# Attention-and-expert block on one core: GELU splits placed behind the gated values, squares ahead of two GELU pairs, up banks released by the GELU's read, other filler counts

**Profile.** One profiled execution on the slowest core, in us unless ns is written; L12 is line 12 of the kernel. 1 busy time (PEld: TensorE's weight loads), 2 busy tenths in 40 slices (PEclk: granted clock), 3 DMA queues, 4 the chain that ended last, 5 costly groups with the idle time before them and its releaser, 6 DMA issues. The chain is left out here.

```text
span 699.8 us, 12023 instructions
## 1 busy us (share of the span) xinstructions
PE 657.2 (94%) x4564; PEld 574.2 (82%) x4564; DVE 476.9 (68%) x1042; ACT 448.4 (64%) x810; POOL 193.0 (28%) x290
## 2 busy tenths in 40 slices
PE   8789999999899999999999999999998999899993
PEld 7468999576688898898898898898886788489993
DVE  6844400357979989989989989988999877510001
ACT  5224443079689899898899798897796243244440
POOL 6250111320033116216216216214233221500112
PEclk9979999999999999999999999999999999889998
DMA  8989960521011011021022022011011094207700
GB/s 271 335 280 326 357 211 23 160 86 61 31 61 50 27 46 63 15 76 56 22 76 76 1 75 76 1 46 46 1 46 46 14 375 170 65 12 248 255 23 26
DMA packets 53011, 74.10 MB, mean 106 GB/s; under 512 B 4775, under 2 KB 44796, under 8 KB 52953
## 3 DMA queue, kind: packets, MB, share of 16 engines
q1 hardware_dynamic: 48600, 59.84, 26.2%
q0 software_dynamic: 4352, 13.49, 5.4%
HBM read 58.26 MB, written 15.20 MB: 105 GB/s over the span
## 5 line engine op out<-in xcount | busy, mean ns | idle before, releaser
L1671 PE MATMUL bank<-zt_h,w_in_h 128*128 128x512 f32 x192 | 79.8, 416 | 3.5 <-DVE qg L1342 1.5
L992 PE MATMUL bank<-xdt,ring 128*128 128x160 f32 x512 | 77.2, 310 | 4.0 <-ACT hid L822 2.6
L992 PEld LDWEIGHTS bank<-xdt,ring 128*128 128x128 f32 x512 | 73.9, 198 | 6.0 <-ACT hid L822 3.3
L1671 PE MATMUL bank<-yt_h,w_h 128*128 128x256 f32 x256 | 73.6, 287 | 5.0 <-DVE yt_l L1452 2.7
L784 DVE SCALAR_TENSOR_TENSOR xo<-bank,gate,xg 128x256 f32<-128x256 f32 x20 | 9.3, 482 | 99.7 <-PE bank L1019 99.7
L1673 PE MATMUL bank<-zt_h,w_in_l 128*128 128x512 f32 x192 | 75.6, 394 | 0.0
L1672 PE MATMUL bank<-zt_l,w_in_h 128*128 128x512 f32 x192 | 75.6, 394 | 0.0
L1005 PE MATMUL bank<-hid,ring 128*128 128x160 f32 x512 | 72.8, 300 | 1.5 <-DVE idx_s L768 0.7
L1671 PE MATMUL bank<-w_h,ht_h 128*128 128x256 f32 x256 | 73.6, 288 | 0.0
L822 ACT ACTIVATE hid<-bank,b1t 128x160 f32<-128x160 f32 x128 | 50.2, 396 | 35.3 <-remote 9.7
L1005 PEld LDWEIGHTS bank<-hid,ring 128*128 128x128 f32 x512 | 70.4, 190 | 2.3 <-issue 2.3
(11 more groups left out here) (256 smaller groups left out, 1631.6 us busy)
## 6 DMA issues: line engine op xcount, KB each, us to landing
ring<-in_L_ffn_w SPq DMA_DIRECT2D x32, 1024.0 KB, 10.6
z_mid<-zb POOLq DMA_DIRECT2D x8, 512.0 KB, 3.4
zr<-z_mid SPq DMA_DIRECT2D x16, 256.0 KB, 2.8
xr<-x_mid SPq DMA_DIRECT2D x16, 256.0 KB, 3.6
out<-xq POOLq DMA_DIRECT2D x16, 256.0 KB, 4.3
zb<-x_mid SPq DMA_DIRECT2D x7, 512.0 KB, 4.5
xc<-in_L_attn_x SPq DMA_DIRECT2D x4, 512.0 KB, 4.6
ring<-in_L_attn_x SPq DMA_DIRECT2D x4, 512.0 KB, 8.1
```

The costliest lines, as they stand in the source:

```text
L992: ins = T.matmul(bank[b][:, 0:CAP], w1_of(s)[:, k, m * P:(m + 1) * P], xdt[:, k, e * CAP:(e + 1) * CAP], start=k == 0, stop=k == KD - 1)
L1671: T.matmul(out, left[0], right[0], start=start, stop=False)
```

**Old kernel.**

| what | before |
|---|---|
| median of 3 runs | 702.8 us (702.68 to 703.57) |
| profiled execution, its own time | 701.53 us |
| span of the profile | 699.8 us |
| TensorE matmul busy | 657.2 us (94%) |
| VectorE busy | 476.9 us (68%) |
| ScalarE busy | 448.4 us (64%) |
| VectorE busy in 324 to 376 us, of 52 | 48.41 us |
| ScalarE busy in the same stretch | 46.83 us |
| first up matmul of the block shown below | at 355.85 us |

**Task.**

```python
q = x @ Wq; k = x @ Wk; v = x @ Wv; a = x @ Wa          # a: real and imaginary halves
a_c = sigmoid(abs(a_c)) * exp(1j * angle(a_c))
g = x @ Wg
y = q * scan(a_c, k * v)                                 # h[t] = a[t] * h[t-1] + kv[t]
y = (y * (g * sigmoid(g)) @ Wo).real
y = layer_norm(y + x, ln1_scale, ln1_bias)
h = gelu(y @ W1 + b1)
out = layer_norm(h @ W2 + b2 + y, ln2_scale, ln2_bias)
```

**Patch.** In five places of the list, which are walked seven times in all, `split` 4 goes behind `gated` 0 and so does `split` 5; `square` goes from behind `mix_stats` to ahead of `gelu` 6. The semaphore that frees an up bank is raised by the GELU's two reads of it and no longer by the copy behind them. The fillers ahead of the first output projection are 18 and no longer 11; of the later blocks but the last they are 2, and no longer 3 (block 1) or 5.

```diff
 STEPS = (
-    (-2, "up", 5), (-1, "turned_back", 0), (1, "z_norm", 0), (0, "fold", 2), (0, "load_quarter", 0),
-    (-1, "scan", 0), (0, "project", 3), (-1, "scan", 1), (-2, "gelu", 4), (-2, "gelu", 5), (-2, "split", 4),
-    (-1, "rotate", 0), (-2, "next_turn", 0), (0, "read", 3), (-1, "back", 0), (-2, "split", 5), (-2, "up", 6),
-    (0, "project", 4), (-2, "up", 7), (-1, "gated", 0), (0, "read", 4), (0, "fold", 4), (-1, "gated", 1),
+    (-2, "up", 5), (-1, "turned_back", 0), (1, "z_norm", 0), (0, "fold", 2), (0, "load_quarter", 0), (-1, "scan", 0),
+    (0, "project", 3), (-1, "scan", 1), (-2, "gelu", 4), (-2, "gelu", 5), (-1, "rotate", 0), (-2, "next_turn", 0),
...
+    (-2, "up", 5), (-1, "turned_back", 0), (1, "z_norm", 0), (0, "fold", 2), (0, "load_quarter", 0), (-1, "scan", 0),
+    (0, "project", 3), (-1, "scan", 1), (-2, "gelu", 4), (-2, "gelu", 5), (-1, "rotate", 0), (-2, "next_turn", 0),
+    (0, "read", 3), (-1, "back", 0), (-2, "up", 6), (0, "project", 4), (-2, "up", 7), (-1, "gated", 0),
+    (-2, "split", 4), (-2, "split", 5), (0, "read", 4), (0, "fold", 4), (-1, "gated", 1), (0, "square", 0),
+    (-2, "gelu", 7), (-2, "split", 7), (-1, "mix_stats", 0), (0, "read", 5), (0, "size", 0), (0, "root", 0),
+    (0, "denominator", 0), (-1, "mix_norm", 0), (0, "inverse", 0), (0, "fold", 5), (-1, "mix_turn", 0),
...
-        gelu_done = [sem(f"geluq_done{k}") for k in range(2)]
+        up_read, gelu_done = sem("up_read"), sem("geluq_done")
...
             def split(b, j):
-                v.wait_ge(gelu_done[m % 2], b.n * 4 + (2 * q + m // 2 + 1))
+                v.wait_ge(gelu_done, b.n * KF + j + 1)
...
             def gelu(b, j):
                 for t in range(2):
-                    ins = S.activation(hf[m % 2][:, t, :], upb[m % 2][:, t * QW:(t + 1) * QW],
-                                       ACT.Gelu_apprx_tanh, bias=b1_t[:, 2 * m + t:2 * m + t + 1])
-                    own.step(ins)
-                own.after()
-                S.activation(ht_h[:, 2 * m:2 * m + 2, :], hf[m % 2][:], ACT.Copy).then_inc(gelu_done[m % 2], 1)
+                    S.activation(hf[m % 2][:, t, :], upb[m % 2][:, t * QW:(t + 1) * QW], ACT.Gelu_apprx_tanh,
+                                 bias=b1_t[:, 2 * m + t:2 * m + t + 1]).then_inc(up_read, 1)
+                act.wait_ge(up_read, 2 * (b.n * KF + j + 1))
+                S.activation(ht_h[:, 2 * m:2 * m + 2, :], hf[m % 2][:], ACT.Copy).then_inc(gelu_done, 1)
...
             def wo(b, q):
-                    keep_busy(11, o_attn)
+                    keep_busy(18, o_attn)
                 wait(pe, o_attn_read, quarter_no)
                 if 0 < b.n < NB - 1 and q == 0:
-                    keep_busy(3 if b.n == 1 else 5, o_attn)
+                    keep_busy(2, o_attn)
...
             def up(b, j):
                 if b.n == 0 and j == KF // 2:
-                    pe.wait_ge(gelu_done[0], 2)
+                    pe.wait_ge(up_read, 2 * (KF // 2 - 1))
                     keep_busy(7, upb[0])
...
-                wait(pe, gelu_done[m % 2], b.n * 4 + (2 * q + m // 2))
+                wait(pe, up_read, 2 * (b.n * KF + j - 1))
```

More of the change, by code:

```diff
@@ L97 @@
+    (0, "project", 3), (-1, "scan", 1), (-2, "gelu", 4), (-2, "gelu", 5), (-1, "rotate", 0), (-2, "next_turn", 0),
+    (0, "read", 3), (-1, "back", 0), (-2, "up", 6), (0, "project", 4), (-2, "up", 7), (-1, "gated", 0),
+    (-2, "split", 4), (-2, "split", 5), (0, "read", 4), (0, "fold", 4), (-1, "gated", 1), (0, "square", 0),
     (-2, "gelu", 6), (-2, "logits", 0), (-1, "wo", 0), (0, "project", 5), (-2, "split", 6), (-2, "down", 1),
-    (-2, "gelu", 7), (-2, "split", 7), (-1, "mix_stats", 0), (0, "square", 0), (0, "read", 5), (0, "size", 0),
@@ new lines @@
+    (0, "denominator", 0), (-1, "mix_norm", 0), (0, "inverse", 0), (0, "fold", 5), (-1, "mix_turn", 0),
+    (0, "load_quarter", 1), (1, "z_turn", 0), (-2, "out_stats", 1), (-1, "wo", 1), (-1, "mix_split", 0),
+    (-1, "up", 0), (-1, "up", 1), (-2, "out_norm", 1), (1, "z_low", 0), (1, "project", 0), (0, "tangent", 0),
+    (0, "gate_half", 0), (0, "gate", 0), (-1, "gelu", 0), (-1, "gelu", 1), (-1, "split", 0), (-1, "split", 1),
+    (1, "read", 0), (-1, "up", 2), (-1, "up", 3), (0, "tangent", 1), (-1, "gelu", 2), (-1, "split", 2),
@@ L108 @@
+    (-1, "gelu", 3), (2, "z_stats", 0), (-1, "split", 3), (1, "project", 1), (-1, "mix_stats", 1), (0, "phase", 0),
+    (1, "read", 1), (0, "rounding", 0), (-2, "next_turn", 1), (-1, "down", 0), (1, "fold", 1), (-1, "mix_norm", 1),
+    (-1, "mix_turn", 1), (0, "turns", 0), (-1, "out_stats", 0), (-1, "mix_split", 1), (-2, "logits", 1),
+    (3, "load_z", 0), (1, "project", 2), (1, "read", 2), (-1, "out_norm", 0), (-1, "up", 4),
 )
@@ L112 @@
     (-5, "up", 5), (-4, "turned_back", 0), (-2, "z_norm", 0), (-3, "fold", 2), (-3, "load_quarter", 0),
[L113 to L117, removed]
+    (-4, "scan", 0), (-3, "project", 3), (-4, "scan", 1), (-5, "gelu", 4), (-5, "gelu", 5), (-4, "rotate", 0),
+    (-5, "next_turn", 0), (-3, "read", 3), (-4, "back", 0), (-5, "up", 6), (-3, "project", 4), (-5, "up", 7),
+    (-4, "gated", 0), (-5, "split", 4), (-5, "split", 5), (-3, "read", 4), (-3, "fold", 4), (-4, "gated", 1),
+    (-3, "square", 0), (-5, "gelu", 6), (-5, "logits", 0), (-4, "wo", 0), (-3, "project", 5), (-5, "split", 6),
+    (-5, "down", 1), (-5, "gelu", 7), (-5, "split", 7), (-4, "mix_stats", 0), (-3, "read", 5), (-3, "size", 0),
     (-3, "root", 0), (-3, "denominator", 0), (-4, "mix_norm", 0), (-3, "inverse", 0), (-3, "fold", 5),
@@ L122 @@
     (-4, "split", 1), (-2, "read", 0), (-4, "up", 2), (-4, "up", 3), (-3, "tangent", 1), (-4, "gelu", 2),
[L123 to L161, removed]
@@ L162 @@
-    (-1, "gelu", 3), (-1, "split", 3), (-1, "count", 0), (-1, "mix_stats", 1), (-1, "place", 0),
-    (-2, "next_turn", 1), (-1, "down", 0), (-1, "mix_norm", 1), (-1, "mix_turn", 1), (-1, "out_stats", 0),
-    (-1, "mix_split", 1), (-2, "logits", 1), (-1, "out_norm", 0), (-1, "busy", -7), (-1, "up", 4), (-1, "up", 5), (-1, "gelu", 4),
-    (-1, "gelu", 5), (-1, "split", 4), (-1, "next_turn", 0), (-1, "split", 5), (-1, "hot", 0), (-1, "up", 6),
-    (-1, "up", 7), (-1, "gelu", 6), (-1, "logits", 0), (-1, "split", 6), (-1, "down", 1), (-1, "list_tokens", 0),
@@ L167 @@
-    (-1, "busy", -7), (-1, "gelu", 7), (-1, "split", 7), (-1, "rows", 0), (-1, "out_stats", 1),
-    (-1, "out_norm", 1), (-1, "next_turn", 1), (-1, "logits", 1),
-    (-1, "list_rows", 0),
+    (-4, "split", 2), (-4, "gelu", 3), (-1, "z_stats", 0), (-4, "split", 3), (-2, "project", 1), (-4, "mix_stats", 1),
+    (-3, "phase", 0), (-2, "read", 1), (-3, "rounding", 0), (-5, "next_turn", 1), (-4, "down", 0), (-2, "fold", 1),
+    (-4, "mix_norm", 1), (-4, "mix_turn", 1), (-3, "turns", 0), (-4, "out_stats", 0), (-4, "mix_split", 1),
@@ new lines @@
+    (-5, "logits", 1), (-2, "project", 2), (-2, "read", 2), (-4, "out_norm", 0), (-4, "up", 4), (-4, "up", 5),
+    (-3, "turned_back", 0), (-1, "z_norm", 0), (-2, "fold", 2), (-2, "load_quarter", 0), (-3, "scan", 0),
+    (-2, "project", 3), (-3, "scan", 1), (-4, "gelu", 4), (-4, "gelu", 5), (-3, "rotate", 0), (-4, "next_turn", 0),
+    (-2, "read", 3), (-3, "back", 0), (-4, "up", 6), (-2, "project", 4), (-4, "up", 7), (-3, "gated", 0),
+    (-4, "split", 4), (-4, "split", 5), (-2, "read", 4), (-2, "fold", 4), (-3, "gated", 1), (-2, "square", 0),
@@ new lines @@
+    (-4, "gelu", 6), (-4, "logits", 0), (-3, "wo", 0), (-2, "project", 5), (-4, "split", 6), (-4, "down", 1),
+    (-4, "gelu", 7), (-4, "split", 7), (-3, "mix_stats", 0), (-2, "read", 5), (-2, "size", 0), (-2, "root", 0),
+    (-2, "denominator", 0), (-3, "mix_norm", 0), (-2, "inverse", 0), (-2, "fold", 5), (-3, "mix_turn", 0),
+    (-2, "load_quarter", 1), (-1, "z_turn", 0), (-4, "out_stats", 1), (-3, "wo", 1), (-3, "mix_split", 0),
+    (-3, "up", 0), (-3, "up", 1), (-4, "out_norm", 1), (-1, "z_low", 0), (-1, "project", 0), (-2, "tangent", 0),
@@ new lines @@
+    (-2, "gate_half", 0), (-2, "gate", 0), (-3, "gelu", 0), (-3, "gelu", 1), (-3, "split", 0), (-3, "split", 1),
+    (-1, "read", 0), (-3, "up", 2), (-3, "up", 3), (-2, "tangent", 1), (-3, "gelu", 2), (-3, "split", 2),
+    (-3, "gelu", 3), (-3, "split", 3), (-1, "project", 1), (-3, "mix_stats", 1), (-2, "phase", 0), (-1, "read", 1),
+    (-2, "rounding", 0), (-4, "next_turn", 1), (-3, "down", 0), (-1, "fold", 1), (-3, "mix_norm", 1),
+    (-3, "mix_turn", 1), (-2, "turns", 0), (-3, "out_stats", 0), (-3, "mix_split", 1), (-4, "logits", 1),
@@ new lines @@
+    (-1, "project", 2), (-1, "read", 2), (-3, "out_norm", 0), (-3, "up", 4), (-3, "up", 5), (-2, "turned_back", 0),
+    (-1, "fold", 2), (-1, "load_quarter", 0), (-2, "scan", 0), (-1, "project", 3), (-2, "scan", 1), (-3, "gelu", 4),
+    (-3, "gelu", 5), (-2, "rotate", 0), (-3, "next_turn", 0), (-1, "read", 3), (-2, "back", 0), (-3, "up", 6),
+    (-1, "project", 4), (-3, "up", 7), (-2, "gated", 0), (-3, "split", 4), (-3, "split", 5), (-1, "read", 4),
```

(26 more changed lines are left out.)

**Estimate beforehand.** The prediction took TensorE to bound the steady stretch, VectorE and ScalarE following closely. It summed 702.8 + 1.8 (six blocks) + 0.8 (last block) - 1.1 (bank release) = 704.3 us, 8 times in 10 between 699.3 and 707.3.

**Outcome.** New time over old: 1.0079, so slower.

| what | before | after |
|---|---|---|
| median, 20 runs each | 702.74 us (699.05 to 704.78) | 707.78 us (703.66 to 711.05) |
| ratio of after to before, 95% interval | | 1.0079 [1.0061, 1.0096] |
| profiled execution, its own time | 701.53 us | 707.61 us |
| span of the profile | 699.8 us | 705.9 us |
| TensorE / VectorE / ScalarE busy | 657.2 / 476.9 / 448.4 us | 653.8 / 478.0 / 446.3 us |

Of the names: kv at L1427 of the changed kernel (L1428 before) is the rotated sum, yo the gated values that the output projection reads, vn the sum with the residual and its statistics, yt_h and yt_l the high and low part of the up matmuls' input, t_c the denominators. A block's first quarter comes first, so its yt_l marks the block's place in time.

The account below looks back on a forecast made before the run.

Parts of the forecast that it names:

- the early projection is lost at the next up matmuls: Output projection of each block: begins about 0.8 us earlier, but that gain was expected to be lost at the next up matmuls.
- the shift of the statistics: VectorE behind the last GELU pairs' split: residual's statistics, squared sum and denominators move about 1.0 us back.
- a block grows by about 0.3 us: Each block: yt_l ends near 356.1 where it ended at 355.80, so about 0.3 us more; six blocks, 1.8 us.
- The step from yt_h to yt_l: End of the block's chain: ScalarE's copy into yt_h begins near 354.8 us and yt_l ends near 356.1 us.
- yo 1.2 us earlier: VectorE ahead of the output projection: two splits moved behind the gated values end yo 1.2 us earlier.
- the last block and the bank release together: Last block's chained splits, GELU and statistics: about 0.8 us lost; up banks' earlier release, at the ht_h waits: 1.1 us back.
- the 18 fillers: First block, ahead of the first output projection: the fillers fill a wait that is there already; no term in the sum.
- The rival: VectorE's down-matmul wait may absorb its delay, earlier projection keeps 0.6 us a block: 698.5 us; faster by over 0.2%: 0.32.

**Why the prediction was right on the cause and wrong on the size.**

Forecast was 704.3 us, between 699.3 and 707.3; the kernel takes 707.78 us, 0.79% more than before (ratio 1.0079, 95% interval 1.0061 to 1.0096).

**The main cause.** The last two GELU pairs of each block's second quarter start late, VectorE stands idle for 0.34 + 0.70 = 1.04 us at their splits, and the residual's statistics, the denominators, yt_h and yt_l follow behind. That chain sets a block's length: 51.87 us before, 52.94 us after, 5.25 us over five blocks of the two profiles. Each of the two moves holds the pairs back. The runs named here stood beside runs of the kernel before with a median of 701.07 us, to which their ratios are. The squares ahead of them wait for the rotated sum, and with the squares alone moved the kernel took 712.44 us (ratio 1.0163). The splits behind the gated values free the GELU's buffers late, and with the splits alone moved it took 707.59 us (1.0092). The prediction named the squares only. In the changed kernel they are what comes last, but by little: split 4 ends at 343.87 + 0.69 = 344.56 us, the squares at 344.33 + 0.61 = 344.94 us, and the pair starts at 344.86. With both undone and the fillers and the bank release kept it took 702.83 us (1.0023, interval 0.9995 to 1.0051), and with four buffers for the GELU's values in place of two, the splits left where the change puts them and the squares back, 701.82 us (1.0006, 0.9986 to 1.0025).

**Right: the early projection is lost at the next up matmuls.** The prediction had the output projection begin about 0.8 us earlier and the next up matmuls wait all the same. Counted from the yt_l before it, the projection begins at 344.19 - 307.39 = 36.80 us where it began at 341.50 - 303.93 = 37.57 us: 0.77 us earlier. TensorE's wait for yo (the gated values) fell from 5.1 to 2.1 us in all, and its wait for yt_l (the low part of the up matmuls' input) rose from 2.7 to 12.0 us. The kernel with four GELU buffers shows it most plainly: its projection starts early, with at most 0.26 us of wait in the steady blocks, no GELU of these blocks waits for a split, and it still only ties with the kernel before.

**Right: the shift of the statistics.** About 1.2 + 1.0 us was forecast between the rotated sum and the residual's sum. It grew from 343.54 - 338.91 = 4.63 us to 348.37 - 341.42 = 6.95 us, by 2.32 us. That yt_h would follow with an unchanged distance held too: 10.17 us before, 10.16 us after.

**Wrong: the size of the term "a block grows by about 0.3 us".** It grows by 1.07 us. In parts: from yt_l to the next rotated sum 0.96 us less, from there to the residual's sum 2.32 us more, from there to yt_h 0.01 us less, from the start of yt_h to the end of yt_l 0.29 us less. Two steps of the forecast make nearly all the difference.

- The step from yt_h to yt_l, 354.8 to 356.1, took 1.3 us for both operations of yt_l. That fits only where the first of them starts behind the first half of yt_h. The code has one wait for both halves, and in the profile after yt_l starts at 359.45, behind both copies (358.53 + 0.82 = 359.35), and ends at 360.33: 1.80 us. Before, yt_h was done at 353.71 + 0.82 = 354.53 and VectorE had other work until 354.93, so in the kernel before this wait was hidden. That is 0.5 us a block.
- "yo 1.2 us earlier" took the two splits off at their full 0.6 us each. They had stood between operations that depend on each other and so filled gaps. From yt_l's end to the next rotated sum the kernel before takes 390.80 - 355.80 = 35.00 us and the changed one 394.37 - 360.33 = 34.04 us: 0.96 us, not 1.2. That is 0.24 us a block.

Together 0.3 + 0.5 + 0.24 = 1.04 us. The prediction counted six blocks. Five show 1.02 to 1.07 us; the first, from the first block's yt_l to the second's, grew by 0.72 us (53.39 to 54.11 us). That makes 0.72 + 5.25 = 5.97 us where 1.8 us was forecast. Whether a wait for each half of yt_h would give the 0.5 us back was not tried.

**The other terms.** Forecast for the last block and the bank release together was 0.8 - 1.1 = -0.3 us; the stretch from the seventh block's yt_l on took 62.53 us before and 62.57 us after. With the step order of before and only the bank release and the fillers changed it took 61.91 us (512.07 to 573.98). So the release is worth about 0.6 us there and not the 1.1 us of the sum: the waits for ht_h, 2.3 us, are gone, and one of 0.6 us for the GELU's read stands in their place. The moves cost the other 0.66 us, near the 0.8 us forecast, though not at the place that was named: in front of the seventh block's up matmuls TensorE waited 2.65 us, the granted clock was lower behind it (last section), and the stretch to the next yt_l took 19.19 us (519.05 to 538.24) where it took 18.49 us before. For the 18 fillers no gain was forecast; from the first projection to the first yt_l it is 10.50 us (189.95 to 200.45) where it was 11.42 us (187.31 to 198.73), 0.92 us less. Together: 5.97 + 0.04 - 0.92 = 5.09 us.

**The rival**, faster at 698.5 us (its six blocks of 0.6 us and 1.1 us for the bank release give 698.1), held that VectorE's wait for the down matmuls would absorb the delay. It did on VectorE: out_stats, with 1.78 us of idle time in front of it in this block of the kernel before, has none in the changed kernel. But ScalarE's copy into yt_h hangs on the denominators and not on that wait, so the delay went past it.

**What to carry to other kernels.**

Where two engines hand work to and fro, moving an operation off the path of one consumer puts it in front of another: ask what the moved operation frees (here a buffer that the next GELU pair wants) and what the one that is moved ahead waits for. When a step is timed from a row in which its engine was busy with something else, its own wait is hidden there; read the waits in the code, not only in the row. An engine's early start is worth nothing if its next input comes from the same ring as before.

**What the runs showed of the hardware.**

**Behind a 128x1024 product, an operation of VectorE that needs its result started 0.13 us later than one that doesn't.** Kernel before, then changed kernel:

```profile
337.18 1.22 DVE L1422 TENSOR_TENSOR t_a<-t_a,t_c 128x1024 f32<-128x1024 f32 x1
338.31 0.68 DVE L1459 TENSOR_TENSOR ht_l<-hf,ht_h 128x512 fp32r<-128x512 f32 x1
338.91 1.22 DVE L1428 TENSOR_TENSOR kv<-kv,t_a 128x1024 f32<-128x1024 f32 x1
```

```profile
340.16 1.22 DVE L1421 TENSOR_TENSOR t_a<-t_a,t_c 128x1024 f32<-128x1024 f32 x1
341.42 1.23 DVE L1427 TENSOR_TENSOR kv<-kv,t_a 128x1024 f32<-128x1024 f32 x1
```

The split, which needs nothing of the product in front of it, starts 1.13 us behind that product's start; the sum, which waits for it on a semaphore, starts 1.26 us behind. So a split taken out from between two such operations gives back 0.47 us (1.73 - 1.26) and not its 0.60 us. The Trainium skill, VectorE: DVE Perf Modes, section "The DRAIN you can't avoid", says that a next operation that is not held starts earlier, and this trace agrees: 1.13 us against 1.26 us. The same section reports eight copies that took as long with a semaphore after each as with one after the last. That does not carry over to this pair, where the operation that waits on the semaphore starts 0.13 us later.

**The granted clock fell behind a wait, and fillers kept it up.** In the kernel before TensorE waited 2.22 us for the first yo; then the granted clock averaged 0.58 of 2.4 GHz over 188 to 192 us (its two levels are 1.2 and 2.4 GHz), and the eight matmuls of the projection took 2.52 us. With 18 fillers in front the wait was 0.72 us, the clock stayed at 1.00, and they took 1.99 us (1.99 us too in the four other kernels with 18 fillers):

```profile
187.31 2.52 PE L1750 MATMUL bank<-wo_f,yo 128*128 128x256 f32 x8 [2.22 <-DVE yo L1431]
```

```profile
189.95 1.99 PE L1748 MATMUL bank<-wo_f,yo 128*128 128x256 f32 x8 [0.72 <-DVE yo L1430]
```

With both moves undone and two fillers per block, one wait of 1.18 us was followed by a granted clock of 0.50 over 290 to 292 us, and that projection took 3.08 us. Two other waits of that kernel of the same length, 1.19 and 1.18 us, left the clock at 1.00, and the projections behind them took 1.99 us. The stretch of the slow one:

```profile
288.00:290.00 2.00, 1.21 (x5) 1.05 (x6) 2.00 (x5) 1.99 (x4) 0.00 (x0) 0.88 0.00 0
290.00:292.00 2.00, 2.00 (x6) 1.65 (x5) 0.89 (x3) 1.28 (x1) 0.00 (x0) 0.50 0.00 0
```

The columns are the stretch, its length, busy us of TensorE's matmuls, its weight loads, VectorE, ScalarE and GpSimd (with counts), then the granted clock and two figures of the DMA. In the changed kernel the clock averaged 0.70 over 520 to 524 us, behind a wait of 2.65 us for yt_l, and the stretch to the next yt_l took 19.19 us where it took 18.49 us in the kernel before. Whether fewer fillers cost clock often enough to matter in the median stays open: the ratio with both moves undone, 1.0023, has an interval that includes 1.
